# The products of probabilities with V in the second attention: four groups a batch, or one

## What was changed

All four groups of a batch are issued in one place, step 3 of the next batch, after the transposes of that step. The ring of transposed probabilities has ten tiles in place of four, and the wait of the copy into it follows.

```diff
-    T_LAG, PV_LAG = 3, 5
+    T_LAG, RING = 3, 10
+    PV_STEPS = {3: (-1, (0, 2, 4, 6))}
...
-        prob_t = [m.sb(f"prob_t{j}", [P, KC * S]) for j in range(4)]
+        prob_t = [m.sb(f"prob_t{j}", [P, KC * S]) for j in range(RING)]
...
-                if n >= 4:
-                    dve.wait_ge(pv_done, (n - 4) // 2 + 1)
-                nc.vector.tensor_copy(prob_t[n % 4][:, :], ps_p[n % 2][:, 0:KC * S]).then_inc(t_ready, 1)
+                if n >= RING:
+                    dve.wait_ge(pv_done, (n - RING) // 2 + 1)
+                nc.vector.tensor_copy(prob_t[n % RING][:, :], ps_p[n % 2][:, 0:KC * S]).then_inc(t_ready, 1)
...
-                                               prob_t[(n + j) % 4][0:rows, kc * S:(kc + 1) * S],
+                                               prob_t[(n + j) % RING][0:rows, kc * S:(kc + 1) * S],
...
-                    if h % 2 == 1 and head_exists(n - PV_LAG):
-                        weighted(n - PV_LAG)
+                    if h in PV_STEPS:
+                        back, heads = PV_STEPS[h]
+                        if exists(b + back):
+                            for first in heads:
+                                weighted((b + back) * H + first)
```

## What the kernel has to compute

```python
q = (x @ Wq).reshape(b, n, HEADS, DIM_HEAD).transpose(0, 2, 1, 3)
k = (context @ Wk).reshape(b, m, HEADS, DIM_HEAD).transpose(0, 2, 1, 3)
v = (context @ Wv).reshape(b, m, HEADS, DIM_HEAD).transpose(0, 2, 1, 3)
scores = jnp.einsum('bhnd,bhmd->bhnm', q, k) * scale
attn = jax.nn.softmax(scores, axis=-1)
out = jnp.einsum('bhnm,bhmd->bhnd', attn, v)
out = out.transpose(0, 2, 1, 3).reshape(b, n, HIDDEN)
return out @ Wo + bo
```

## Where the time went without the edit

| | before |
|---|---|
| median of 3 runs | 2588.68 us (2580.16 to 2593.66) |
| the profiled execution's own time, and its span | 2588.28 us, 2586.5 us |
| busy in the span: TensorE, VectorE, ScalarE, GpSimd | 91%, 64%, 45%, 46% |
| TensorE busy from 1300 to 1400 us, in the second attention | 99.28 of 100 us, granted clock 1.00 |
| VectorE, ScalarE, GpSimd busy in the same 100 us | 70.62, 55.78, 78.81 us |

### Its profile

How to read it: one execution, slowest core, us unless ns; L and a number is a source line. 1 busy time by engine, 2 the same in 40 slices (tenths; PEclk the granted TensorE clock), 3 DMA queues, 4 the chain that set the end, 5 groups by cost and what they waited for, 6 DMA issues and landing times. The chain is left out here.

```text
span 2586.5 us, 52464 instructions
## 1 busy us (share of the span) xinstructions
PE 2359.2 (91%) x18157; PEld 2098.7 (81%) x18157; DVE 1663.5 (64%) x3971; ACT 1167.0 (45%) x2328; POOL 1201.7 (46%) x1175
## 2 busy tenths in 40 slices
PE   3699999997269995999999999869999999999999
PEld 2488888886269994888888888769999999999998
DVE  5477777776558873677677766565555555555555
ACT  2355555554147762555555555423333333333332
POOL 4254444443510004878777777533433343333343
PEclk9799999997579997999999999779999999999999
DMA  4555455442256743333333332000000000000001
GB/s 132 125 122 119 113 119 114 113 102 101 84 178 226 241 172 105 80 74 78 79 76 78 78 75 68 23 19 13 19 12 18 12 18 12 18 12 15 16 12 51
DMA packets 140219, 201.84 MB, mean 78 GB/s; under 512 B 43850, under 2 KB 121362, under 8 KB 134418
## 3 DMA queue, kind: packets, MB, share of 16 engines
q1 hardware_dynamic: 120530, 163.72, 23.3%
q0 software_dynamic: 19520, 35.91, 5.0%
HBM read 106.49 MB, written 23.59 MB: 50 GB/s over the span
## 5 line engine op out<-in xcount | busy, mean ns | idle before, releaser
L2021 POOL TENSOR_TENSOR e_hid_s<-e_hid,e_hid_s 128x512 fp32r<-128x512 f32 (+1 forms) x231 | 271.2, 1174 | 548.7 <-ACT e_hid_s L2080 548.7
L2049 DVE TENSOR_TENSOR e_hid<-e_sg,e_ps_u 128x512 f32<-128x512 f32 (+1 forms) x231 | 145.7, 631 | 379.9 <-ACT e_sg L2073 320.7
L880 POOL TENSOR_SCALAR a_prob<-a_prob,a_row_inv 100x361 f32<-100x361 f32 x256 | 307.1, 1201 | 135.3 <-DVE a_row_inv L929 127.8
L2033 DVE SCALAR_TENSOR_TENSOR all_acc<-e_ps_d,e_wt,all_acc 128x256 f32<-128x256 f32 x825 | 343.1, 476 | 1.2 <-PE e_ps_d L61 1.2
L352 DVE TENSOR_REDUCE a_neg_max<-a_ps_e 100x1 f32<-100x361 f32 x512 | 248.1, 526 | 69.3 <-PE a_ps_e L565 68.7
L2080 ACT CAST e_hid_s<-e_hid 128x512 fp32r<-128x512 f32 (+1 forms) x231 | 132.9, 575 | 339.3 <-DVE e_hid L2049 225.3
L61 PE MATMUL a_ps_x<-a_ctx_s,a_wk_s 128*128 128x362 f32 x1152 | 245.7, 350 | 24.7 <-DMA all_lower<-in_lower 18.5
L61 PE MATMUL a_ps_x<-a_wv_s,a_ctx_s 128*128 128x256 f32 (+3 forms) x1152 | 245.8, 349 | 7.8 <-DVE a_o_row L381 6.4
L921 DVE TENSOR_REDUCE a_neg_max<-a_ps_s 100x1 f32<-100x361 f32 x256 | 135.8, 531 | 178.3 <-PE a_ps_s L1115 177.2
L1054 ACT ACTIVATE a_prob<-a_ps_s,a_neg_max 100x361 f32<-100x361 f32 x256 | 144.3, 564 | 217.5 <-DVE a_neg_max L921 207.6
L2073 ACT ACTIVATE e_sg<-e_ps_g 128x512 f32<-128x512 f32 (+1 forms) x231 | 127.7, 553 | 241.2 <-PE e_ps_g L61 241.2
(11 more groups left out here) (225 smaller groups left out, 5128.8 us busy)
## 6 DMA issues: line engine op xcount, KB each, us to landing
w_w<-in_w SPq DMA_DIRECT2D x40, 1024.0 KB, 6.7
a_ks<-a_kl SPq DMA_DIRECT2D x256, 90.5 KB
a_ks<-a_kt_s SPq DMA_DIRECT2D x256, 90.2 KB, 3.1
a_ctx<-in_ctx POOLq DMA_DIRECT2D x32, 361.0 KB, 3.6
a_ks<-a_kt_s POOLq DMA_DIRECT2D x128, 90.2 KB, 2.8
a_ctx<-in_ctx SPq DMA_DIRECT2D x32, 361.0 KB, 3.4
a_qs<-q_parts SPq DMA_DIRECT2D x96, 100.0 KB, 4.1
fe_w<-in_we SPq DMA_DIRECT2D x17, 384.0 KB, 3.0
```

Source lines behind the costliest of these rows:

```text
L880: nc.gpsimd.tensor_scalar(prob[n % 6][:, 0:NK], prob[n % 6][:, 0:NK], row_inv[:, b % 2, h:h + 1], None, ALU.mult).then_inc(n_ready, 1)
L2021: nc.gpsimd.tensor_tensor(hid_s[q][1][:, 0:cols], hid[q][:, 0:cols], hid_s[q][0][:, 0:cols].bitcast(F32), ALU.subtract).then_inc(hid_low, 1)
L2033: nc.vector.scalar_tensor_tensor(acc[:, t, :], ps_d[k][:, 0:D], wt[p][:, t:t + 1], acc[:, t, :], ALU.mult, ALU.add).then_inc(acc_ready, 1)
L2049: nc.vector.tensor_tensor(hid[q][:, 0:cols], sg[q][:, 0:cols], ps_u[q][:, 0:cols], ALU.mult).then_inc(hid_ready, 1)
```

## Timing with the edit

The kernel now needs 1.2% less time.

The changed kernel takes 2555.13 us (median of 4 runs, 2551.1 to 2556.66), beside 2586.6 us for the kernel before (now the median of 4 runs, 2580.16 to 2593.66): a ratio of 0.988, 95% interval 0.9855 to 0.9904, so 31 us less. The profiled execution took 2556.43 us with a span of 2554.6 us. The page of after has the same number of matmuls in 33.6 us less of busy time.

A forecast was written before the change was run, and what follows sets the result against it. TensorE was taken to bound the second attention. Savings of 26 and 3 us, less 3 us of new waits and 2 us in the drain, gave 24 us less: 2565 us, between 2554 and 2583.

The forecast's parts named there:

- TensorE bounds the stage: Second attention: only transposes of probabilities wait noticeably, 5.1 us over 1000 to 1600 us, so TensorE savings come off the time.
- each merged group saves 0.27 us: Groups of 64-column products: one directly following another saves about 0.27 us; three of these in 32 batches are 26 us.
- The way in: From transposes into a group: start to start 0.35 us with a group, 0.21 us without, so 0.14 us more.
- The way out: From a group to the next work: 0.67 us, against 0.54 us for its twelve weight loads, so 0.13 us more.
- GpSimd's wait at step 4: Groups ahead of step 4's transposes give GpSimd some 1.6 us more; about 3 us of the 5.1 us wait goes.
- 3 us would be given back at steps 5, 0 and 2: Steps 5, 7 and 1, each 0.8 us shorter, leave normalisation for these steps little slack: 3 us of new waits.
- the end of the stage: In the drain, without projections to fill TensorE, three groups move behind the last transposes: 2 us more.
- The way to the other side: Scores-to-transpose chain becomes the limit, TensorE waits over 1 us per batch for GpSimd: 2600 us; slower by over 0.5%: 0.04.

## Afterwards

### Why the prediction was right

The gain came from where it was looked for. The main cause: TensorE pays for every change between its 128-column work and the 64-column products of probabilities with V, 0.32 us for going in and out, and the new order makes one such pair a batch instead of four. Three pairs less are 0.96 us a batch, 29 us over batches 1 to 30, out of 31 us in all. Three runs show it. With all groups left in their new place but one K matmul put between each two, the kernel took 2581.9 us beside 2583.1 for the one before: the whole gain was gone. With every product of probabilities with V made 128 columns wide, putting the four groups in one place left an even batch at 23.02 us beside 23.03. With the ring of ten tiles alone nothing changed (2582.4 us, ratio 0.9998). The wide products also ended the alternation between the two halves of the output rows, so whether the width or this alternation makes the change dear stays open.

The forecast was 2565 us, between 2554 and 2583, and the measured 2555.1 us lies 1 us above the lower end. Some 2 of the 10 us between are the base: it was made from 2588.7 us for the kernel before, of which the median is now 2586.6.

That TensorE bounds the stage, so that time saved there comes off the end: right. TensorE was over 99% busy in a stretch of 100 us before and after, while two batches went from 39.90 to 37.85 us.

That each merged group saves 0.27 us, 26 us in all: right mechanism, too small by 0.05 us, and this is most of the 7 us between the 24 us forecast and the 31 us measured. The way in, taken as 0.14 us, is 0.15: the first product starts 0.35 us after the transposes, other work 0.20 us. The way out was taken as 0.67 us less the 0.54 us of twelve weight loads, but those 0.54 us contain the length of the last load, which overlaps the next group when one follows: four groups took 2.23 us where one took 0.67, so a following group costs 0.52 us and the way out 0.15. Another 0.02 us lay in the work behind a group, where the K projection to the next scores takes 1.10 us instead of 1.08. A group taken out of a step saved 0.84 us, and one added behind another cost 0.52.

The Trainium skill, TensorEngine Tiling (Array Packing), Key Properties, says that "Changing tiling mode (not just tile) drains the TensorE"; the runs here agree, and their size for it is 0.32 us to 64 columns and back.

That GpSimd's wait at step 4 would shrink, worth 3 us: right in kind, too small. It went altogether in the odd batches, 2.68 us to 2.14 us in the step, 8 us over 15 batches. That 3 us would be given back at steps 5, 0 and 2 in waits for GpSimd's normalisation: the wrong engine. TensorE's idle before the transposes fell from 5.2 to 0.5 us over 600 us, so no such wait came. What came was a wait for VectorE's subtraction that makes the lower part of K and so frees the bank which the K projection writes next, at step 2 of every odd batch, where ScalarE first does 1.07 us on Q and then the upper part of K: 0.4 us each, 6 us in all. Net of both 2 us were won where none was forecast. Both terms were some 3 to 5 us too small, and that they nearly cancelled was luck.

That the end of the stage, where no projections fill TensorE, costs 2 us: right in sum (from the last batch's first scores to the next stage 27.58 us became 29.78), by another way, and so by luck. The four groups took 4.17 us at the lower granted clock (0.50) instead of 2.29, and the last output product behind them took 1.94 us at 1.00, to which the clock had risen at 1622.3 us, instead of the 3.71 it had taken at 0.50 before. Why the clock rose again earlier was not tried; it had been at 0.50 from 1652 us on in the kernel before, behind steps in which TensorE waited for GpSimd and VectorE, and in the kernel after it was at 0.50 from 1616 to 1620 us behind such steps and at 1.00 from 1624 to 1628 us.

The way to the other side, a softmax chain that becomes the limit after steps shortened by 0.8 us, with TensorE waiting over 1 us a batch for GpSimd, did not come about: the transposes waited 0.5 us in 600.

### What to carry to other kernels

Where TensorE is the limit, count how often its work changes between column widths, and price a change by the rows: start to start of a group in its place, against what the same group adds directly behind another one (here 0.84 and 0.52 us). If buffers are cheap, make the ring deep enough to put such groups behind one another, and choose the place by which engine is late there; with two groups in step 7 and two in step 3 the same two merges saved 0.60 us in an even batch and 0.32 in an odd one, which kept most of its wait for GpSimd and got the one for VectorE. At the end of the stage the gathered groups stand on the path, and there they cost (2.2 us here).

### What the runs showed of the hardware

With one K matmul between two groups, its weight load started with the matmul instead of ahead of it, and so did the load of the group behind it. Between two pieces of 128-column work the load runs ahead: in the kernel before, the loads of the transposes start at 1304.73 us, behind the Q projection's matmuls, and the transposes themselves at 1304.89.

```profile
1304.73 0.40 PEld L1145 LDWEIGHTS a_ps_p<-all_ident,a_prob 100*128 100x128 f32 x3
```

Twelve products of 100 columns cost 0.52 us with 64-column weights that alternate between the two halves of the output rows, and 1.34 us with 128-column weights. That is 2.6 times. It is not the price of the two tiles alone, as the wide products also load twice the columns (191 ns a load in the trace, against 136). The Trainium skill, TensorEngine Tiling (Array Packing), Theoretical Speedup, gives "Up to 2×" where a dimension is at most 64; no run here has 64-column products without the two tiles, so none measures that.

The 64-column loads last 132 to 140 ns each in the trace and yet follow one another every 43 ns on average (36 more of them in 2.10 less 0.54 us), so that about three are under way at once. The single records have them in pairs, about 7 ns apart, and a pair about every 86 ns.
